# A dense-graph loop in halves, row transfers of 112 and 13 partitions, gathers up front and a fourth weight slot, in a graph and expert network on one core

## The chip, the core and the metric

One core of a Trainium2 chip runs the whole program. The metric is the device time of one execution in microseconds (us). "Before" was run three times: 1927.92 us in the median, 1922.19 to 1930.46. One further execution was recorded by the hardware profiler; all rows below are from it.

## The reference, cut to what matters

The state `x` has 1250 nodes (rows) and 768 features. Four residual blocks follow one another, each behind a layer norm:

```python
x = x + gcn_block(layernorm(x))        # 32-wide low-rank adapter, two GCN layers
x = x + switch_moe(layernorm(x))       # 16 experts of 64 tokens, 768 -> 384 -> 768
x = x + gat_block(layernorm(x))        # 8 heads of 96, elu, then 1 head of 768
x = x + expert_attention(layernorm(x)) # 3 causal attentions, gated
```

The graph has 41,250 weighted edges `(src, dst, edge_weight)`, sorted by `dst`. `switch_moe` gives each token to the expert with the largest router probability; an expert takes 64 tokens at most, and a token without a place keeps its normed row instead of an expert's result. The block then adds router probability times that row.

## The kernel before, in words

**Layout.** The rows are 10 tiles of 125 nodes, since 10 x 125 = 1250, so nearly every tensor of rows has 125 partitions. Each stage is a block in which the five engines run their own instruction streams, tied by semaphores; the next block begins when all have ended. In order: a layer norm with transposes (`norm_and_turn`, lines 106 to 177, with the load of `x` at line 2168 beside it), `dense_graph`, `gcn`, `route_norm`, `route`, `experts`, a norm, the two GAT layers, a norm, `expert_attention`.

**The load of x.** SP issues five DMAs of 750 KB, each of two tiles (125 partitions x 2 x 768 x 4 bytes). DVE takes the statistics of a pair once its semaphore has 16, then means, reciprocals and the first pass of the norm; PE transposes, and ACT copies the transposed tiles out (L160).

**`dense_graph`.** It turns the edge list into two dense 1250 x 1250 matrices: `MT` (weights, f32) and `CT` (edge counts). The edges stand in 330 chunks of 125 (one edge to a partition). The matrices are made in 50 windows of 25 destination columns. For each window the program knows the first and the last chunk that touches it (`limits`, read from SBUF into registers), and loops over these chunks four at a time (`GR = 4`). For a chunk g the engines build one-hot matrices in bf16:

- `A[g, 3]`, 125 x 128: one where the column is the edge's source within its tile (DVE, L378).
- `G[g]`, 125 x 250: one where the column is the edge's source tile and its destination within the window (DVE, L380, against `key`, the edge's number minus the window's start).
- `A[g, 0..2]`: `A[g, 3]` times the three bf16 parts of the weight. DVE makes part 0 of three chunks in four (L383), ACT part 1, every other part 2 and one part 0 (L481), POOL every other part 2 (L300).

PE multiplies each `A[g, i]` with `G[g]` into a PSUM bank (L446), four products a chunk, behind waits per chunk on DVE, ACT and every other time POOL. A matmul with zeros opens the window's bank (L436), another closes it (L450); ACT copies the bank to `MT` and `CT` (L489). Every window here has 7 or 8 chunks, so each takes two turns of four. DVE, ACT and POOL each copy the scalars of the next four chunks first (L372 and L373, L476, L296).

**`route_norm` and `route`.** SP starts the expert weights: the stream has 16 transfers (`STREAM`: for eight pairs of experts a `wi` and a `wo` of 2.36 MB each), held in a ring of `SLOTS = 3` slots; the first three are loaded here, the rest when PE has released a slot. `route` norms the tokens into `XN`, stores `XN` twice in DRAM (`normd` and `eo`, five DMAs of two tiles each, L769), and works out which token goes where; its last DVE instruction is L901. The block ends when the stores have landed.

**`experts`.** POOL gathers the 128 tokens of a pair from `normd` by an indirect DMA (L952) into one of two buffers, three pairs ahead; PE multiplies; DVE copies the result out (L1057); POOL scatters it into `eo` (L963), where tokens without a place still have their normed row. At the end SP (L932) and ACT (L1044) load `eo` back tile by tile into `XN`, and DVE adds it, times the router probability, to `X` (L1060).

**Later stages.** The GAT loads one row per head to all 125 partitions (`load_row`, L1096) and stores and reloads the shift rows (`load_shifts`, L1104). `expert_attention` stores the ten tiles of the result from SP, each when its last sum is done (L1685).

Of the kernel before, what the change touches and what calls it, by code (L numbers as in the profile page):

```python
# [21 lines left out]
N, D = 1250, 768  # L22
# [8 lines left out]
BANKS = 8  # L31

# [51 lines left out]
def norm_and_turn(nc, name, src, dst, out, stat, eps_col, ident, ps, lo=None, src_in=None, consts=None, beside=None):  # L84
# [4 lines left out]
    with ExitStack() as c:  # L89
# [96 lines left out]
def graph_inputs(nc, c, room):  # L186
# [6 lines left out]
         "b1": room[:NT, 4 * D:4 * D + H_GCN], "b2": room[:NT, 5 * D:6 * D],  # L193
# [20 lines left out]
def dense_graph(nc, low, cst, XT, MT, CT, ps):  # L214

    GR = 4
    PACK = 512
    BY_ACT = 2
    with ExitStack() as c:
# [3 lines left out]
        def sem(name):  # L223
# [8 lines left out]
        edge = sb("edge", [EPC, NC_E + GR, 5])  # L232
        wrest = sb("wrest", [EPC, NC_E])
        mine = sb("mine", [EPC, GR, 5])
        key = sb("key", [EPC, GR])
        act_edges, pool_edges = sb("act_edges", [EPC, GR, 5]), sb("pool_edges", [EPC, GR, 5])
# [14 lines left out]
        A = sb("A", [EPC, GR, 4, 128], BF16)  # L251
        G = sb("G", [EPC, GR, T * WIN], BF16)

# [3 lines left out]
        hot_one, hot_dve, hot_act, hot_pool, used, win_done, win_out = (  # L257
            sem("hot_one"), sem("hot_dve"), sem("hot_act"), sem("hot_pool"), sem("used"), sem("win_done"), sem("win_out"))
        copied, copied_act, copied_pool = sem("copied"), sem("copied_act"), sem("copied_pool")
# [13 lines left out]
        def count(eng, r):  # L273

            return eng.snap(r, min_val=0, max_val=NWIN * (NC_E + GR))

        @block.gpsimd
        def _(pool):
# [10 lines left out]
            pool.sem_inc(hot_pool, 1)  # L289
            begun = counter(pool, "begun_pool")  # L290
            with pool.Fori(0, NWIN) as w:
                first, end = limits(pool, w)
                with pool.Fori(first, end, GR) as ch:
                    at = count(pool, begun)
                    pool.wait_ge(hot_pool, at + 1)
                    nc.gpsimd.tensor_copy(pool_edges[:], edge[:, bass.ds(ch, GR), :]).then_inc(copied_pool, GR)  # L296
                    pool.wait_ge(copied_pool, at + GR)
                    for g in range(0, GR, 2):
                        pool.wait_ge(used, at + (g + 1))
                        nc.gpsimd.tensor_scalar(A[:, g, 2, :], lo_iota[:], pool_edges[:, g, 0:1], pool_edges[:, g, 4:5],  # L300
# [1957 lines left out]
```

## Time and profile before

| | us |
|---|---|
| median of three runs | 1927.92 |
| profiled execution, its own time | 1926.13 |
| span of its instructions | 1924.9 |
| `dense_graph`'s loop over windows | 296.4 of it |

TensorE's mean granted clock over the span was 0.919. PE was busy for 79% of the span, DVE for 59%, ACT for 33% and POOL for 18%; 106.31 MB were moved by DMA. In an instruction row stand, in order, the line, engine, operation, output and inputs with their shapes and the number of instructions; behind the bar the busy time in us, the mean duration of one in ns, and the idle time of the engine just before them with what ended it. Busy time is a union: where instructions of one engine overlap it is less than their number times the mean. In a row of the timeline the start and the duration in us come first, and idle time and its releaser stand at the end in brackets. Rows of windows give each engine's busy time and its instructions, PEclk (TensorE's granted clock, 1.00 is full), the mean busy share of the 16 DMA engines, and GB/s.

### The profile page before, as it was taken

The page shows a single profiled execution, that of the slowest core. Times are in us where ns is not written, and L with a number is a line of the kernel's source. Part 1 is how long each engine was busy: PE and PEld are TensorE (multiplying, and loading weights), DVE is VectorE, ACT ScalarE, POOL GpSimd, SP SyncE. Part 2 cuts the span into 40 slices and gives each one's busy share as a digit, 9 for nine tenths or more (in the row PEclk, how much of TensorE's full clock was granted, in tenths as well). Part 3 has the DMA queues.
Part 4 walks back from the last instruction along what each step waited for, and adds up shares of the span by engine and source line. Part 5 has one row for each costly group of instructions (what it writes and reads, how often), then busy time and mean ns, then how long its engine had stood idle before and what let it go on. Part 6 is the DMA issues. An engine that isn't in the chain of part 4 may idle for free. (4 is left out here: it accounts for less than half of the span.)

```text
span 1924.9 us, 28160 instructions
## 1 busy us (share of the span) xinstructions
PE 1525.6 (79%) x8595; PEld 1123.4 (58%) x8596; DVE 1127.9 (59%) x2715; ACT 626.1 (33%) x1575; POOL 352.5 (18%) x428
## 2 busy tenths in 40 slices
PE   3788888889935761696188887999987999999997
PEld 2344444576534320453187776455545888888886
DVE  3788988835572102599999997342123654254254
ACT  2599999500020100410155555130002222122122
POOL 0366666330020110000000000300004510310300
PEclk9899999989955896798599998999998999999998
DMA  4000000100153893222012201100002100100111
GB/s 137 1 0 0 0 0 0 41 0 27 64 201 121 316 392 135 70 61 78 0 39 42 53 27 50 22 26 1 0 1 66 36 17 1 50 17 1 33 41 41
DMA packets 77402, 106.31 MB, mean 55 GB/s; under 512 B 31676, under 2 KB 56377, under 8 KB 76195
## 3 DMA queue, kind: packets, MB, share of 16 engines
q1 hardware_dynamic: 75389, 96.97, 15.7%
q0 software_dynamic: 1280, 6.29, 0.9%
q10 hardware_dynamic: 650, 1.92, 0.3%
q8 instruction: 56, 0.92, 0.2%
q14 instruction: 27, 0.21, 0.0%
HBM read 90.33 MB, written 14.85 MB: 55 GB/s over the span
## 5 line engine op out<-in xcount | busy, mean ns | idle before, releaser
L1357 PE MATMUL ps<-B,gat_room 125*125 125x97 f32 x1600 | 195.1, 278 | 88.8 <-DVE gat_room L1317 88.8
L1357 PEld LDWEIGHTS ps<-B,gat_room 125*125 125x125 f32 x1600 | 182.3, 190 | 102.0 <-DVE gat_room L1317 99.6
L446 PE MATMUL ps<-g_G,g_A 125*128 125x250 bf16 x1600 | 212.3, 271 | 26.1 <-ACT g_A L481 9.3
L481 ACT ACTIVATE g_A<-g_A,g_act_edges 125x128 bf16<-125x128 bf16 x700 | 224.1, 390 | 9.6 <-DVE g_A L378 3.8
L446 PEld LDWEIGHTS ps<-g_G,g_A 125*128 125x128 bf16 x1600 | 132.5, 97 | 107.1 <-issue 56.1
L300 POOL TENSOR_SCALAR g_A<-g_lo_iota,g_pool_edges 125x128 bf16<-125x128 int16 x200 | 171.1, 858 | 70.8 <-PE ps L446 63.4
L1312 ACT ACTIVATE gat_room<-gat_room,g_scol 125x1250 f32<-125x1250 f32 x80 | 106.9, 1338 | 102.9 <-DVE gat_room L1306 102.9
L1122 DVE CUSTOM_DVE_ANT_0 g_junk<-g_srow,MN 125x1250 bf16<-125x1250 f32 x90 | 131.5, 1461 | 9.1 <-DMA g_srow<-ald 6.2
L1306 DVE SCALAR_TENSOR_TENSOR gat_room<-g_ab,g_scol 125x1250 f32<-125x1250 f32 x80 | 121.1, 1514 | 2.0 <-PE ps L1357 1.6
L1317 DVE SCALAR_TENSOR_TENSOR gat_room<-gat_room,CT 125x1250 f32<-125x1250 f32 x80 | 116.7, 1459 | 1.4 <-ACT gat_room L1312 1.3
L380 DVE TENSOR_SCALAR g_G<-g_key_iota,g_key 125x250 bf16<-125x250 int16 x400 | 115.5, 289 | 0.0
L1698 POOL CAST a_wh<-a_raw 128x768 fp32r<-128x768 f32 x24 | 23.6, 983 | 497.8 <-PE ps L1728 250.8
L378 DVE TENSOR_SCALAR g_A<-g_lo_iota,g_mine 125x128 bf16<-125x128 int16 x400 | 101.8, 254 | 4.2 <-PE ps L446 0.6
L383 DVE TENSOR_SCALAR g_A<-g_lo_iota,g_mine 125x128 bf16<-125x128 int16 x300 | 95.1, 317 | 0.0
L1726 PE MATMUL ps<-xh,a_wh 128*128 128x500 f32 (+1 forms) x216 | 77.4, 358 | 3.1 <-DVE a_qkl L2096 3.1
L1299 PE MATMUL ps<-gat_room,B 128*125 128x384 f32 x240 | 79.4, 494 | 0.0
L1299 PE MATMUL ps<-gat_room,A 128*125 128x384 f32 x240 | 77.7, 486 | 0.0
L1727 PE MATMUL ps<-xl,a_wh 128*128 128x500 f32 (+1 forms) x216 | 77.1, 357 | 0.0
L1728 PE MATMUL ps<-xh,a_wl 128*128 128x500 f32 (+1 forms) x216 | 77.1, 357 | 0.0
L1208 POOL MEMSET A<- 125x10 f32 x1 | 0.1, 115 | 408.5 <-POOLq L1510 408.5
L156 ACT ACT_TABLE_LOAD x3 | 3.8, 1283 | 201.4 <-PEq L1450 127.6
L1462 PE MATMUL ps<-A,MN 125*125 125x385 f32 (+1 forms) x200 | 67.1, 486 | 0.0
(343 smaller groups left out, 3073.1 us busy)
## 6 DMA issues: line engine op xcount, KB each, us to landing
expert_w<-in_L_ffn_wi_dram SPq DMA_DIRECT2D x16, 1152.0 KB, 13.2
expert_w<-in_L_ffn_wo_dram SPq DMA_DIRECT2D x16, 1152.0 KB, 13.9
g_ab<-abd SPq DMA_DIRECT2D x9, 1220.7 KB
g_srow<-ald SPq DMA_DIRECT2D x9, 610.4 KB
c_fold_w<-in_L_gnn_W_dram SPq DMA_DIRECT2D x12, 384.0 KB, 4.7
gat_room<-in_L_gnn_W_dram SPq DMA_DIRECT2D x4, 1152.0 KB, 6.5
a_raw<-in_L_ffn_Wqk_dram SPq DMA_DIRECT2D x12, 384.0 KB, 3.5
X<-in_x_dram SPq DMA_DIRECT2D x5, 750.0 KB
```

Of the source, the lines that this page charges most:

```text
L300: nc.gpsimd.tensor_scalar(A[:, g, 2, :], lo_iota[:], pool_edges[:, g, 0:1], pool_edges[:, g, 4:5], ALU.is_equal, ALU.mult).then_inc(hot_po ...
L378: nc.vector.tensor_scalar(A[:, g, 3, :], lo_iota[:], mine[:, g, 0:1], None, ALU.is_equal).then_inc(hot_one, 1)
L380: last = nc.vector.tensor_scalar(G[:, g, :], key_iota[:].rearrange("p a w -> p (a w)"), key[:, g:g + 1], None, ALU.is_equal)
L383: last = nc.vector.tensor_scalar(A[:, g, 0, :], lo_iota[:], mine[:, g, 0:1], mine[:, g, 2:3], ALU.is_equal, ALU.mult)
L446: last = nc.tensor.matmul(sums[:, off:off + T * WIN], A[:, g, i, :], G[:, g, :], start=False, stop=False, skip_group_check=True)
L481: last = nc.scalar.activation(A[:, g, part, :], A[:, g, 3, :], ACT.Copy, scale=act_edges[:, g, part + 2:part + 3])
L1122: nc.vector.tensor_tensor_reduce(out=rows["junk"][:], in0=rows["srow"][:, h % SRING, :], in1=MN[:, t, :], scale=1.0, scalar=-BIG, op0=ALU. ...
L1299: last = nc.tensor.matmul(ps[:NT, 4 + i % 4, 0:HALF], XT[:, k, t * NT:(t + 1) * NT], w[:, k, h * HALF:(h + 1) * HALF], start=(k == 0), sto ...
L1306: nc.vector.scalar_tensor_tensor(dst, rows["ab"][:, h % 2, 0, :], rows["scol"][:, 0, s, h:h + 1], rows["ab"][:, h % 2, 1, :], ALU.add, ALU ...
L1312: nc.scalar.activation(P, P, ACT.Exp, bias=rows["scol"][:, 1, s, h:h + 1]).then_inc(x_done, 1)
L1317: nc.vector.scalar_tensor_tensor(P, P, 2.0, ct, ALU.min, ALU.mult).then_inc(p_done, 1)
L1357: last = nc.tensor.matmul(ps[:NT, bank, at:at + C + 1], P[:, i % PR, t * NT:(t + 1) * NT], hx[:, s, h, :], start=(s == 0 and t % GO == 0), ...
```

## The change

1. The dense loop takes eight chunks a turn, in two halves of four (`HALF_GR`). DVE makes the one-hots of four chunks with one `tensor_tensor` on 16-bit operands, against scalars that are stored twice side by side (so that the last dimension is a pair); it makes `A[.., 3]`, `G`, and parts 0 and 1. ACT makes part 2. POOL makes no parts: it copies the scalars as pairs, two copies a half. PE, DVE and ACT wait once a half. The key is not taken relative to the window; instead `key_iota` is moved on by 25 after each window. `edge` has its five fields outermost, and the closing zero matmul has 2 columns. `G` lies in the part of `room` that the next stage uses later.
2. Transfers of 125 partitions are issued as 112 and 13 (`ROWS`), and their semaphores count to 32.
3. Only `normd` is stored. All eight gathers are issued at once, into `XN`, which has 128 partitions now; POOL waits for all eight before its first scatter, and the results are scattered into `normd` and loaded back from there.
4. The weight ring has four slots; the fourth lies in `room`.

```diff
+ROWS = ((0, 112), (112, 125))
+LANDED = 16 * len(ROWS)
...
-                    dve.wait_ge(src_in[t // 2], 16)
+                    dve.wait_ge(src_in[t // 2], LANDED)
...
-    GR = 4
+    HALF_GR, GR = 4, 8
-    BY_ACT = 2
...
+        def pairs(x):
+            return x.rearrange("p g (m two) -> p g m two", two=2)
+        def pair_for_all(x, m):
+            return x.unsqueeze(2).broadcast_to([EPC, HALF_GR, m, 2])
+        def for_each_chunk(x, m):
+            return x.rearrange("p (m two) -> p m two", two=2).unsqueeze(1).broadcast_to([EPC, HALF_GR, m, 2])
...
+            def fetch(ch, at):
+                for h in range(2):
+                    chunks = bass.ds(ch + h * HALF_GR, HALF_GR)
+                    pool.wait_ge(hot_dve, at * 2 + (h + 1))
+                    nc.gpsimd.tensor_copy(mine[:, h, :, :, :],
+                                          edge[:, 0:3, chunks].unsqueeze(3).broadcast_to([EPC, 3, HALF_GR, 2])).then_inc(copied, 1)
+                    nc.gpsimd.tensor_copy(key[:, h, :, :],
+                                          edge[:, 4, chunks].unsqueeze(2).broadcast_to([EPC, HALF_GR, 2])).then_inc(copied, 1)
...
+            def one_hots(ch, at):
+                for h in range(2):
+                    dve.wait_ge(copied, at * 4 + (2 * h + 2))
+                    dve.wait_ge(used, at * 2 + (h + 1))
+                    one = pairs(A[:, h, 3, :, :])
+                    nc.vector.tensor_tensor(one, for_each_chunk(lo_iota[:], 64), pair_for_all(mine[:, h, 0], 64),
+                                            ALU.is_equal).then_inc(hot_one, 1)
+                    nc.vector.tensor_tensor(pairs(G[:, h, :, :]), for_each_chunk(key_iota[:].rearrange("p a w -> p (a w)"), T * WIN // 2),
+                                            pair_for_all(key[:, h], T * WIN // 2), ALU.is_equal)
+                    dve.wait_ge(hot_one, at * 2 + (h + 1))
+                    for p in range(2):
+                        last = nc.vector.tensor_tensor(pairs(A[:, h, p, :, :]), one, pair_for_all(mine[:, h, 1 + p], 64), ALU.mult)
+                    last.then_inc(hot_dve, 1)
...
+                each_window(dve, w, begun, one_hots)
+                dve.wait_ge(hot_dve, count(dve, begun) * 2 + 2)
+                nc.vector.tensor_scalar(key_iota[:], key_iota[:], float(WIN), None, ALU.add).then_inc(moved, 1)
+                dve.wait_ge(moved, w + 1)
...
+                    for h in range(2):
+                        pe.wait_ge(hot_dve, at * 2 + (h + 3))
+                        pe.wait_ge(hot_act, at * 2 + (h + 2))
+                        for g in range(HALF_GR):
+                            for i in range(4):
+                                off = 256 * (i == 3)
+                                last = nc.tensor.matmul(sums[:, off:off + T * WIN], A[:, h, i, g, :], G[:, h, g, :],
+                                                        start=False, stop=True, skip_group_check=True)
+                        last.then_inc(used, 1)
...
+                for h in range(2):
+                    act.wait_ge(hot_one, at * 2 + (h + 1))
+                    for g in range(HALF_GR):
+                        n = h * HALF_GR + g
+                        last = nc.scalar.activation(A[:, h, 2, g, :], A[:, h, 3, g, :], ACT.Copy, scale=act_edges[:, n:n + 1])
+                    last.then_inc(hot_act, 1)
...
-SLOTS = 3
+SLOTS = 4
...
-                for copy in (normd, eo[0:N, :]):
-                    sp.dma_start(copy.rearrange("(t p) d -> p t d", p=NT)[:, t:t + 2, :], XN[:, t:t + 2, :]).then_inc(stored, 16)
-            sp.wait_ge(stored, 16 * T)
+                for p0, p1 in ROWS:
+                    sp.dma_start(normd[0:N, :].rearrange("(t p) d -> p t d", p=NT)[p0:p1, t:t + 2, :], XN[p0:p1, t:t + 2, :]).then_inc(stored, 16)
+            sp.wait_ge(stored, LANDED * T // 2)
...
-            eng.dma_start(XN[:, t, :], eo[t * NT:(t + 1) * NT, :]).then_inc(bl[t], 16)
+            for p0, p1 in ROWS:
+                eng.dma_start(XN[p0:p1, t, :], normd[t * NT + p0:t * NT + p1, :]).then_inc(bl[t], 16)
...
-            for q in range(3):
-                gather(q)
             for q in range(PAIRS):
-                if q + 3 < PAIRS:
-                    gather(q + 3)
+                nc.gpsimd.indirect_dma_start(out=xg[:, q, :], out_offset=None, in_=normd[0:N, :],
+                                             in_offset=bass.IndirectOffsetOnAxis(ap=tok_i[:, q:q + 1], axis=0)).then_inc(gl[q], 16)
+            for q in range(PAIRS):
+                pool.wait_ge(gl[q], 16)
+            for q in range(PAIRS):
                 pool.wait_ge(dn_out, 2 * q + 2)
```

The loads of `lnw`, of the GAT's rows and shifts, the store of the shifts and the stores of the result are split in the same way, and every wait on a split transfer counts 32.

## Rows read from the trace of the kernel before

**Rows 1.** Windows: the dense loop, the end of route, the middle of experts.

```profile
69.60:366.00 296.40, 242.20 (x1700) 142.20 (x1700) 263.85 (x1300) 269.44 (x899) 194.22 (x300) 0.99 0.00 0
...
559.00:620.00 61.00, 42.47 (x203) 41.52 (x201) 21.51 (x52) 6.47 (x12) 0.00 (x0) 0.50 0.32 126
635.00:730.00 95.00, 69.89 (x414) 31.42 (x414) 11.64 (x22) 10.02 (x22) 11.77 (x12) 0.98 1.00 373
```

**Rows 2.** The page's costliest groups: what ACT, POOL and DVE make in the loop.

```profile
L481 ACT ACTIVATE g_A<-g_A,g_act_edges 125x128 bf16<-125x128 bf16 x700 | 224.1, 390 | 9.6 <-DVE g_A L378 3.8
...
L300 POOL TENSOR_SCALAR g_A<-g_lo_iota,g_pool_edges 125x128 bf16<-125x128 int16 x200 | 171.1, 858 | 70.8 <-PE ps L446 63.4
...
L380 DVE TENSOR_SCALAR g_G<-g_key_iota,g_key 125x250 bf16<-125x250 int16 x400 | 115.5, 289 | 0.0
...
L378 DVE TENSOR_SCALAR g_A<-g_lo_iota,g_mine 125x128 bf16<-125x128 int16 x400 | 101.8, 254 | 4.2 <-PE ps L446 0.6
```

**Rows 3.** Timeline of PE's weight loads over one window, 189 to 197 us.

```profile
189.34 0.10 PEld L450 LDWEIGHTS ps<-g_zero_b 125*128 125x128 bf16 x1
...
191.08 1.61 PEld L446 LDWEIGHTS ps<-g_G,g_A 125*128 125x128 bf16 x16 [0.39 <-issue]
192.92 0.33 PEld L446 LDWEIGHTS ps<-g_G,g_A 125*128 125x128 bf16 x4 [0.23 <-POOL g_A L300]
...
195.21 0.10 PEld L450 LDWEIGHTS ps<-g_zero_b 125*128 125x128 bf16 x1
...
196.53 0.55 PEld L446 LDWEIGHTS ps<-g_G,g_A 125*128 125x128 bf16 x6 [0.38 <-POOL g_A L300]
```

**Rows 4.** DVE's groups by shape: operations that lie near the new ones.

```profile
L71 DVE TENSOR_SCALAR XN<-X,stat 125x768 f32<-125x768 f32 x10 | 13.4, 1415 | 0.0
...
L128 DVE TENSOR_SCALAR B<-X,stat 125x768 f32<-125x768 f32 x10 | 6.1, 678 | 0.1
...
L1547 DVE TENSOR_SCALAR elu_E<-elu_E 128x500 f32<-128x500 f32 x12 | 5.0, 420 | 5.0 <-ACT elu_E L1538 5.0
...
L723 DVE TENSOR_TENSOR X<-X,XN 125x768 f32<-125x768 f32 x5 | 4.4, 953 | 0.0
...
L1547 DVE TENSOR_SCALAR elu_E<-elu_E 128x250 f32<-128x250 f32 x6 | 1.7, 289 | 0.0
...
L888 DVE TENSOR_TENSOR A<-r_rank,r_p 125x640 f32<-125x640 f32 x2 | 1.6, 822 | 0.0
```

**Rows 5.** Timeline of DVE and ACT in the first layer norm.

```profile
9.31 1.94 DVE L114 BATCH_NORM_STATS2 ln_bn<-X 125x6 f32<-125x384 f32 x4 [9.18 <-DMA X<-in_x_dram]
...
35.45 0.50 DVE L120 BATCH_NORM_AGGREGATE stat<-ln_bn 125x2 f32<-125x12 f32 x5
...
36.19 8.08 ACT L160 ACTIVATE A<-ps 128x375 f32<-128x375 f32 x20
```

**Rows 6.** Timeline from route's last instruction to the first gathers (SP, DVE, POOL).

```profile
559.26 0.30 SPq L769 DMA_DIRECT2D normd<-XN  x1
...
611.24 0.17 DVE L901 SCALAR_TENSOR_TENSOR moe_tok_out<-r_tokf,r_empty 128x8 int32<-128x8 f32 x1
...
622.28 1.20 POOL L952 DMA_INDIRECT A<-normd,moe_tok  x1 [63.85 <-remote]
623.79 0.96 POOL L952 DMA_INDIRECT A<-normd,moe_tok  x1 [0.31 <-issue]
```

**Rows 7.** Timeline of the load back in experts (SP, DVE).

```profile
736.45 7.11 SPq L932 DMA_DIRECT2D XN<-eo  x5
...
744.63 1.95 DVE L1060 SCALAR_TENSOR_TENSOR X<-XN,moe_rp,X 125x768 f32<-125x768 f32 x2 [11.57 <-DMA XN<-eo]
...
769.25 1.95 DVE L1060 SCALAR_TENSOR_TENSOR X<-XN,moe_rp,X 125x768 f32<-125x768 f32 x2 [4.21 <-DMA XN<-eo]
```

**Rows 8.** Timeline of DVE: its wait for a row of the GAT.

```profile
884.54 1.46 DVE L1122 CUSTOM_DVE_ANT_0 g_junk<-g_srow,MN 125x1250 bf16<-125x1250 f32 x1 [2.31 <-DMA g_srow<-ald]
```

**Rows 9.** SP's waits: engine, line, releaser, us in total, times, longest.

```profile
SPq L1573 <- DMA out_dram<-X: 7.5, 1, 7.5
```

More of the change, by code:

```diff
@@ L273, in count, with each_window @@
         def count(eng, r):
-            return eng.snap(r, min_val=0, max_val=NWIN * (NC_E + GR))
+            return eng.snap(r, min_val=0, max_val=NWIN * (NC_E // GR + 1))
+        def each_window(eng, w, begun, work):
+            first, end = limits(eng, w)
+            with eng.Fori(first, end, GR) as ch:
+                work(ch, count(eng, begun))
+                eng.reg_add(begun, begun, 1)
+        def pairs(x):
[4 more added lines that the diff above has]
+            return x.rearrange("p (m two) -> p m two", two=2).unsqueeze(1).broadcast_to([EPC, HALF_GR, m, 2])
         @block.gpsimd
@@ L288, in _ @@
             pool.wait_ge(lims, 1)
-            pool.sem_inc(hot_pool, 1)
+            pool.sem_inc(hot_dve, 2)
             begun = counter(pool, "begun_pool")
-            with pool.Fori(0, NWIN) as w:
[L292 to L300, printed above, removed]
-                                                ALU.is_equal, ALU.mult).then_inc(hot_pool, 2)
-                    pool.reg_add(begun, begun, GR)
+            def fetch(ch, at):
[6 more added lines that the diff above has]
+                                          edge[:, 4, chunks].unsqueeze(2).broadcast_to([EPC, HALF_GR, 2])).then_inc(copied, 1)
+            with pool.Fori(0, NWIN) as w:
+                each_window(pool, w, begun, fetch)
         @block.vector
@@ L469, in _, with last_part, last_parts @@
             begun = counter(act, "begun_act")
[L471 to L484 removed]
+            def last_part(ch, at):
+                act.wait_ge(hot_act, at * 2 + 1)
+                nc.scalar.activation(act_edges[:], edge[:, 3, bass.ds(ch, GR)], ACT.Copy).then_inc(copied_act, 1)
+                act.wait_ge(copied_act, at + 1)
+                for h in range(2):
[4 more added lines that the diff above has]
+                    last.then_inc(hot_act, 1)
+            def last_parts(w):
+                each_window(act, w, begun, last_part)
             def copy_out(w, bank):
@@ L916, in experts @@
         hT = room[:, 7 * D:8 * D].rearrange("p (a f n) -> p a f n", a=2, f=3)
-        gl = [sem(f"gl{i}") for i in range(2)]
+        gl = [sem(f"gl{q}") for q in range(PAIRS)]
         st = [sem(f"st{i}") for i in range(2)]
@@ L1684, in _ @@
                 sp.wait_ge(o_out, 2 * T * (E_ATT - 1) + 2 * t + 2)
[L1685 to L1686 removed]
+                for p0, p1 in ROWS:
+                    sp.dma_start(out[t * NT + p0:t * NT + p1, :], X[p0:p1, t, :]).then_inc(stored, 16)
+            sp.wait_ge(stored, LANDED * T)
         @block.gpsimd
```

180 lines of the change are left out of this document (68 added, 112 removed).

## The prediction

> **What bounds the kernel now.** I read first the windows over the stages. The dense loop holds 296.4 us, in which PE is busy for 242.2, DVE for 263.9 and ACT for 269.4 [rows 1]: three engines near 85%, so no single one sets the pace; hand-overs between them do. 50 windows make 5.93 us each, and in one of them PE's weight loads show where it goes [rows 3]: 16 loads in 1.61 us, so 0.101 a product; hand-overs of 0.23 to 0.41 us within the window; and from the closing zero matmul to the next product 1.74 us (189.34 to 191.08) or 1.32 (195.21 to 196.53). The granted clock is 0.99, that is the 2.4 GHz level, so PE's pace is not the clock's.
>
> The second thing is the transfers. While route stores its tokens, the DMA engines are busy for a share of 0.32, 5 of 16, and move 126 GB/s; while experts stream their weights, the share is 1.00 and the rate 373 GB/s [rows 1]. The first have 125 partitions, the second 128. A pair of tiles (750 KB) at 126 GB/s takes 6.1 us, and the load back shows that step: five pairs, the first added at 744.63, the last at 769.25, 6.15 us apart [rows 7].
>
> Then I looked where something waits for such a transfer: the first statistics (9.18 us) [rows 5], the first gather [rows 6], the load back [rows 7], one row of the GAT (2.31 us) [rows 8] and SP's last wait (7.5 us) [rows 9].
>
> **Part 1, the dense loop.** PE keeps its 32 products a window: 32 x 0.101 = 3.2 us. The gap between windows has its register reads, the limits and the opening zero matmul, all of which stay: 1.32 to 1.74, mean 1.53. The first product of each half waits for DVE and ACT; two hand-overs at 0.23 to 0.41 make 0.5 to 0.8. PE's window is then 5.2 to 5.6, and 4.8 if the hand-overs are hidden.
>
> DVE's new operation, a `tensor_tensor` on 16-bit operands, is nowhere in the trace. On f32 it costs (953 - 822)/128 = 1.02 ns an element and 167 ns fixed [rows 4]; a one-source operation (420 - 289)/250 = 0.52 on f32 [rows 4] and (289 - 254)/122 = 0.29 on 16 bits [rows 2]. The one-source price halves with 16 bits, so for two sources I take half of 1.02, 0.52 (rounded up). 512 elements then take 433 ns and 1000 take 687; five of L723 end 0.08 us a piece sooner than their durations add up (4.4 busy for 5 x 0.953) [rows 4], so a half costs 3 x 0.433 + 0.687 - 0.3 = 1.7 us. Two halves, the shift of the key (250 elements of 16 bits, 0.29 [rows 2]) and what DVE now idles a window, (296.4 - 263.9)/50 = 0.65 [rows 1], or a gap like PE's, 1.53, make 4.3 to 5.2. ACT makes 8 parts instead of 14, 8 x 0.32 (224.1/700 [rows 2]) = 2.6 us, where it now spends 4.5; it was the busiest and no longer matters. POOL loses its 171.1 us of parts [rows 2] and keeps copies that are fetched a half ahead.
>
> So PE's floor leads with DVE close behind: I take 5.3, and 50 x (5.3 - 5.93) = **-31**. The ends for the unknown price: at the 16-bit one-source pace (0.29) DVE falls well behind PE and 4.8 is left, -57; at the f32 pace (1.02) a half is 3 x 0.69 + 1.19 - 0.3 = 2.95 us and a window 6.8 (idle 0.65) to 7.7 (1.53), taken as 7.2, +64. I stand at the middle pace, since the nearest pair of rows shows the halving. The edge fields in one piece may save a little of DVE's copies ahead of the loop, but there it waits for PE: 0. The 2-column closing matmul is inside the gap's bound.
>
> **Part 2, 112 and 13 partitions.** 112 is 7 x 16, and what 16 engines carry is shown by the 128-partition loads; with the 13 behind it I take 750 KB / 373 GB/s = 2.0 us a pair in place of 6.15.
>
> Layer norm: the first pair lands at about 9.2, so at 5.1, and the five are in by 13.2. DVE then never waits: from 5.1, statistics 5 x 1.94, aggregates 2 x 0.5 [rows 5], the first pass of the norm for five tiles 3.05 (L128, 6.1 for ten [rows 4]) and about 0.5 of reciprocals give 19.4; ACT's run of 20 copies, which ends the stage, starts near 19.8 instead of 36.19 [rows 5]: **-16** (-12 if PE's transposes or the second copies feed it late, -17 at best).
>
> Load back: it is issued at 736.45, and 744.63 is 2.0 us of latency and one transfer later [rows 7], so the first add begins at 740.6. After that DVE's adds, 0.975 each, take 9.8 us, as long as the transfers (10). The end moves from 771.2 to 750.4: **-21** (-15 if a tile takes 1.5 us). The extra issues, ten more DMAs on SP and ACT, lie within the transfers.
>
> The GAT's wait of 2.31 us [rows 8] is for a transfer of 625 KB, 5.0 us now and 1.7 then: **-2.3**. SP's last wait [rows 9] holds a tile of 384 KB, 3.0 us now and 1.0 then: **-2**. The shift rows, `lnw` and the second GAT's loads end no wait that is on the path: 0, and PE's or DVE's work covers them as it does now.
>
> **Part 3, one copy, all gathers first.** DVE is done with route at 611.41, but the first gather is issued at 622.28 [rows 6]: ten stores of 6.15 us from 559.3 end at 620.8. Five stores split in two end by 570, or by 590 if splitting gave nothing; either way before DVE. The gather then goes out about 1.4 us behind DVE (as it does behind the stores now), at 612.8: **-9.5**. POOL issues eight gathers at 1.5 us [rows 6], 12 us, in a queue that has nothing else; PE waits for the first alone. POOL's new wait for all eight stands ahead of its first scatter, which needs a whole pair of experts computed, 95 us / 6.5 = 14.6 us a pair now [rows 1], behind PE's first input: all have landed by then, so 0.
>
> **Part 4, the fourth slot.** In the 95 us of experts with the DMA full, 13 weight pairs of 2.36 MB, 5 gathers and 7 scatters of 0.39 MB pass: 35.4 MB, which is 373 GB/s x 95. Now one load fewer and no gathers: 31.1 MB, 83.4 us, **-11.5**. PE is busy for 69.9 us of it [rows 1], so it stays below; -8 if PE's waits per pair come up, -12 at best. The fourth load is 6.3 us more in route's norm; the stores that come behind it have some 20 us to spare.
>
> **The sum.** -31 - 16 - 21 - 2.3 - 2 - 9.5 - 11.5 = -93.3. Against the profiled execution's 1926.1 that is 1832.8; the median of the runs stands 1.8 us above that execution, which I leave in the range: **1833**.
>
> **Rivals.** *The 16-bit two-source operation runs at the f32 pace.* Then the loop gives +64 and the rest -62: 1928, with some 22 us to either side (windows of 6.8 and 7.7). For it: no such row exists. Against it: the halving of rows 2 and 4. Chance 0.09, of which 0.05 within the bound of "same", 0.03 slower, 0.01 faster.
>
> *Splitting gives nothing.* The two pieces might together take as long as one 125-partition transfer. Then the terms -16, -21, -2.3 and -2 are gone, and the loop, the store and the slot, -52, are left: 1874. For it: nothing in the rows has 112 partitions. Against it: the share of 0.32 says that 11 engines stand idle in such a transfer, and 128 partitions fill all 16 [rows 1]. Chance 0.06. The Trainium skill, "DMA: Bandwidth & Descriptors", section "Rules for kernel authors", speaks against this change: two transfers to disjoint partition ranges serialize on the same 16 engines, so one should issue one transfer; by that rule the time would be 1874. The trace has no split transfer to test it, only a 125-partition one that does not use the engines.
>
> *POOL's fetch is kept out while DVE works (slower).* L71 took 1415 ns while L128, of the same shape, took 678 [rows 4], and the first ran beside POOL's adds; so DVE and POOL can hold each other up. Part 1 makes every DVE operation of the loop a two-source one, and POOL's two copies a half must fit between them. If they can't, they come one after the other with DVE; a POOL instruction in this loop takes 0.858 us [rows 2], so a half is 1.7 + 1.7 and a window 6.8 + 0.29 + 0.65 to 1.53, 7.7 to 8.6, say 8.0: +104, and with the rest -62 the kernel is at 1968. It decides once a window is over 5.93 + 62/50 = 7.2 us, that is when the fetch adds over 1.2 us to a half. Against it: the fetch is a half ahead, and has DVE's whole other half to be done in. Chance 0.07. The Trainium skill, "SBUF — State Buffer", section "SBUF: two separate sides", states it as a rule: DVE with two SBUF inputs and a GpSimd operation that reads SBUF hold one port pair in turn, each for a whole instruction. By that rule a copy waits for one DVE operation at most, so its own price lies between none and this rival's.
>
> **How the numbers follow.** The forecast as worked out has 0.78. Its own range is 1805 (loop -57, the rest at best) to 1862 (loop at 5.6 us, -16, layer norm, load back and slot at their weak ends). The range 1805 to 1880 adds the case without splitting, and leaves out the two others, 0.16. Runs of this kernel lie within 0.4% of one another, so 0.5%, 9.6 us, is about what can be told from no change. Faster: 0.78 + 0.06 + 0.01 = 0.85. Same: 0.05. Slower: 0.03 + 0.07 = 0.10.
>
> **What would show it.** Right: windows 5.3 us apart; DVE's 512- and 1000-element operations at 0.43 and 0.69 us; a DMA share near 1 during the load of `x` and ACT's 20 copies from about 20 us; the first gather within 2 us of DVE's last instruction in route; the full-DMA part of experts near 83 us; the load back done in 14 us. Wrong: 0.69 and 1.19 us for DVE's operations (first rival), a share of 0.3 with both pieces (second), copies of POOL near a microsecond with DVE waiting for them (third).

## The result, and the profile after

The changed kernel took 1825.34 us in the median of four runs (1815.4 to 1826.64), against 1928.03 before: 0.946 of the time, 95% interval 0.9421 to 0.95. The forecast was 1833, range 1805 to 1880. The profiled execution took 1824.62 us, span 1823.4; before, 1926.13 and 1924.9.

The first and last rows of the lines that bound each stretch, in the two timelines, give where the 101.5 us went:

| stretch | before | after | difference | forecast |
|---|---|---|---|---|
| start to the loop's first product | 72.1 | 60.8 | -11.3 | -16 |
| loop, first to last product | 293.8 | 247.7 | -46.1 | -31 |
| to the first store of the tokens | 193.4 | 193.9 | +0.6 | 0 |
| to route's last DVE instruction | 52.1 | 48.7 | -3.4 | 0 |
| to the first gather | 10.9 | 1.1 | -9.8 | -9.5 |
| to the last scatter | 112.0 | 102.3 | -9.7 | -11.5 |
| to the last add of the load back | 36.9 | 21.1 | -15.8 | -21 |
| to the end | 1153.7 | 1147.7 | -6.0 | -4.3 |

The sum came out 8 us better than forecast because the loop gained 15 more and the split transfers 8 less (-33.1 for -41.3, first row and last two: -16 and -21 and -4.3); route's 3.4 were in no term.

Windows of the changed kernel over the load of x, the loop, route and experts, columns as in [rows 1]:

```profile
0.50:20.00 19.50, 1.51 (x8) 1.54 (x9) 9.72 (x24) 1.59 (x2) 1.70 (x8) 1.00 0.92 216
60.80:308.50 247.70, 193.35 (x1699) 162.03 (x1699) 172.81 (x444) 158.74 (x543) 54.76 (x194) 0.99 0.00 0
...
502.00:552.00 50.00, 39.50 (x203) 38.54 (x202) 21.64 (x52) 6.47 (x12) 0.00 (x0) 0.53 0.25 77
552.30:654.60 102.30, 79.47 (x456) 36.22 (x456) 12.76 (x24) 11.00 (x24) 15.60 (x16) 0.93 0.91 335
```

The load of x has the DMA engines busy for 0.92, but moves 216 GB/s where full engines moved 373 [rows 1]. In the loop PE is busy for 78%, DVE for 70%, ACT for 64%: still no engine is full.

Its groups in the loop, where [rows 2] and [rows 4] had only neighbours of them:

```profile
L501 ACT ACTIVATE g_A<-g_A,g_act_edges 125x128 bf16<-125x128 bf16 x400 | 127.7, 390 | 87.3 <-DVE g_A L392 87.2
...
L398 DVE TENSOR_TENSOR g_A<-g_A,g_mine 125x512 bf16<-125x512 bf16 x200 | 74.9, 414 | 0.0
...
L394 DVE TENSOR_TENSOR gat_room<-g_key_iota,g_key 125x1000 bf16<-125x1000 int16 x100 | 67.4, 674 | 0.0
...
L392 DVE TENSOR_TENSOR g_A<-g_lo_iota,g_mine 125x512 bf16<-125x512 int16 x100 | 42.1, 421 | 73.3 <-issue 68.3 <-PE ps L460 3.0 <-POOL g_key L318 2.0
```

The new operations took 421, 414 and 674 ns; 433 and 687 were forecast. ACT waits for DVE's first one-hot 87 us, and that instruction waits 68 us for nothing that the profile shows.

One window in DVE's timeline and in that of PE's weight loads:

```profile
188.75 0.43 DVE L392 TENSOR_TENSOR g_A<-g_lo_iota,g_mine 125x512 bf16<-125x512 int16 x1 [1.42 <-issue]
189.10 0.67 DVE L394 TENSOR_TENSOR gat_room<-g_key_iota,g_key 125x1000 bf16<-125x1000 int16 x1
189.69 0.75 DVE L398 TENSOR_TENSOR g_A<-g_A,g_mine 125x512 bf16<-125x512 bf16 x2
190.36 0.41 DVE L392 TENSOR_TENSOR g_A<-g_lo_iota,g_mine 125x512 bf16<-125x512 int16 x1
...
192.07 0.23 DVE L404 TENSOR_SCALAR g_key_iota<-g_key_iota 125x250 int16<-125x250 int16 x1
193.72 0.42 DVE L392 TENSOR_TENSOR g_A<-g_lo_iota,g_mine 125x512 bf16<-125x512 int16 x1 [1.42 <-issue]
```

```profile
188.97 0.10 PEld L471 LDWEIGHTS ps<-g_zero_b 125*128 125x128 bf16 x1
189.07 0.10 PEld L469 LDWEIGHTS ps<-g_zero_b 125*128 125x128 bf16 x1
190.60 3.33 PEld L460 LDWEIGHTS ps<-gat_room,g_A 125*128 125x128 bf16 x32 [1.44 <-ACT g_A L501]
193.94 0.10 PEld L471 LDWEIGHTS ps<-g_zero_b 125*128 125x128 bf16 x1
```

A window is 4.97 us (188.75 to 193.72): DVE's two halves 1.6 each, the shift of the key, and 1.42 us of turn-over, in which it makes no one-hots. PE takes its 32 products in one run of 3.33 us. From the closing zero matmul (188.97) to the next product are 1.63 us, and in 1.44 of them PE waits for ACT, which waits for DVE. Hand-overs inside the window are gone.

PE's gap is still as long as before, but it holds something else. Before, the zero matmul that opens the next window was loaded 1.26 us behind the closing one, at 189.34 [rows 3], and the profile shows nothing that it waited for:

```profile
190.60 0.10 PEld L436 LDWEIGHTS ps<-g_zero_b 125*128 125x128 bf16 x1 [1.17 <-issue]
```

(In every second window the profile names ACT's copy of the bank there instead.) Now it follows after 0.10 (188.97 to 189.07). Over 49 turns, closing to opening went from 1.04 us to 0.11 on average, opening to first product from 0.49 to 1.50. The changed code issues the opening matmul ahead of reading the window's limits, where the kernel before read them first; no run separates that from the waits once a half. In the loop's first turn, where the one-hots lay ready, the whole gap is 0.13 us:

```profile
65.80 0.10 PEld L471 LDWEIGHTS ps<-g_zero_b 125*128 125x128 bf16 x1
...
65.93 1.81 PEld L460 LDWEIGHTS ps<-gat_room,g_A 125*128 125x128 bf16 x16
```

The transfers: DVE in the first layer norm (answers to [rows 5]), then the load back (to [rows 7]).

```profile
6.66 1.94 DVE L116 BATCH_NORM_STATS2 ln_bn<-X 125x6 f32<-125x384 f32 x4 [6.54 <-DMA X<-in_x_dram]
9.83 1.94 DVE L116 BATCH_NORM_STATS2 ln_bn<-X 125x6 f32<-125x384 f32 x4 [1.23 <-DMA X<-in_x_dram]
13.18 1.02 DVE L116 BATCH_NORM_STATS2 ln_bn<-X 125x6 f32<-125x384 f32 x2 [1.41 <-DMA X<-in_x_dram]
```

```profile
661.55 1.95 DVE L1079 SCALAR_TENSOR_TENSOR X<-XN,moe_rp,X 125x768 f32<-125x768 f32 x2 [8.20 <-DMA XN<-normd]
...
673.73 1.95 DVE L1079 SCALAR_TENSOR_TENSOR X<-XN,moe_rp,X 125x768 f32<-125x768 f32 x2 [0.78 <-DMA XN<-normd]
```

Pairs land 3.2 us apart where 2.0 were forecast, so DVE still waits for each; ACT's 20 copies begin at 24.25 and not at 19.8. The load back is issued at 656.73 and its last add ends at 675.68, so it takes 19 us, where it took 35 before and 14 were forecast.

SP's last wait (to [rows 9]), and DVE's waits for the GAT's rows before (of which [rows 8] shows one) and after:

```profile
SPq L1595 <- DMA out_dram<-X: 1.9, 1, 1.9
DVE g_junk L1122 <- DMA g_srow<-ald: 6.2, 2, 3.9
DVE g_junk L1144 <- DMA g_srow<-ald: 1.9, 1, 1.9
```

### The profile page after: what moved, and what is told of

It is laid out like the page before. It is cut to its first block and busy times, and to the rows that moved or that the text cites. A ratio compares the mean times of both kernels' runs of the same rounds, so it can differ in the third digit from the quotient of the medians.

```text
span 1823.4 us, 24872 instructions
## 1 busy us (share of the span) xinstructions
PE 1476.0 (81%) x8595; PEld 1138.2 (62%) x8596; DVE 1037.9 (57%) x1865; ACT 516.9 (28%) x1225; POOL 214.4 (12%) x328
## 5 line engine op out<-in xcount | busy, mean ns | idle before, releaser
L460 PE MATMUL ps<-gat_room,g_A 125*128 125x250 bf16 x1600 | 181.7, 271 | 56.8 <-ACT g_A L501 56.8
L460 PEld LDWEIGHTS ps<-gat_room,g_A 125*128 125x128 bf16 x1600 | 152.4, 98 | 87.4 <-ACT g_A L501 71.6
L501 ACT ACTIVATE g_A<-g_A,g_act_edges 125x128 bf16<-125x128 bf16 x400 | 127.7, 390 | 87.3 <-DVE g_A L392 87.2
L392 DVE TENSOR_TENSOR g_A<-g_lo_iota,g_mine 125x512 bf16<-125x512 int16 x100 | 42.1, 421 | 73.3 <-issue 68.3
L398 DVE TENSOR_TENSOR g_A<-g_A,g_mine 125x512 bf16<-125x512 bf16 x200 | 74.9, 414 | 0.0
L394 DVE TENSOR_TENSOR gat_room<-g_key_iota,g_key 125x1000 bf16<-125x1000 int16 x100 | 67.4, 674 | 0.0
L1321 PEld LDWEIGHTS ps<-gat_room,B 128*125 128x125 f32 x240 | 45.8, 191 | 33.0 <-issue 1.7
L1321 PEld LDWEIGHTS ps<-gat_room,A 128*125 128x125 f32 x240 | 45.8, 191 | 33.0 <-issue 1.7
L2119 DVE SCALAR_TENSOR_TENSOR a_qkl<-ps,a_bqk,a_qkh 128x500 fp32r<-128x500 f32 (+1 forms) x30 | 19.3, 649 | 78.5 <-ACT a_qkh L1967 78.5
```

What stands on the lines that cost most here:

```text
L398: last = nc.vector.tensor_tensor(pairs(A[:, h, p, :, :]), one, pair_for_all(mine[:, h, 1 + p], 64), ALU.mult)
L460: last = nc.tensor.matmul(sums[:, off:off + T * WIN], A[:, h, i, g, :], G[:, h, g, :], start=False, stop=True, skip_group_check=True)
L501: last = nc.scalar.activation(A[:, h, 2, g, :], A[:, h, 3, g, :], ACT.Copy, scale=act_edges[:, n:n + 1])
L1321: last = nc.tensor.matmul(ps[:NT, 4 + i % 4, 0:HALF], XT[:, k, t * NT:(t + 1) * NT], w[:, k, h * HALF:(h + 1) * HALF], start=(k == 0), sto ...
```

## The experiments

Each result is the median of its runs; "before" ran beside them on the same chip and had medians of 1924 to 1929 us.

**The loop by itself.** The kernel before, with `dense_graph` taken whole from the changed one, and the piece of `room` that it uses:

```diff
-         "b1": room[:NT, 4 * D:4 * D + H_GCN], "b2": room[:NT, 5 * D:6 * D],
+         "b1": room[:NT, 4 * D:4 * D + H_GCN], "b2": room[:NT, 5 * D:6 * D], "spare": room[:, 6 * D:8 * D],
```

> The kernel before with the new dense loop and nothing else of the change. Theory (the parts add up as the two traces show them by stretch): the loop from its first to its last product shrinks from 293.8 to 247.7 us, so the kernel takes 1928 - 46 = 1882 us, within 4. Rival (the loop gains because it has less company from other parts, or part of it is given back in the graph convolution behind it): 1890 us or more, with windows longer than the 4.97 us of the changed kernel.

1881.45 us, 0.9766 (0.9735 to 0.9798). From its first to its last product the loop took 247.7 us (69.87 to 317.55), as in the changed kernel. The theory holds: nothing of it is given back in the graph convolution behind it (193.5 us to the first store of the tokens, 193.4 before). The last stretch, from the load back to the end, was 3.1 us longer in this profile than before; why is open. Its first product came 2.3 us sooner than before (69.87 for 72.12), so a little of the changed kernel's first row is `dense_graph`'s.

**Whole transfers.**

```diff
-ROWS = ((0, 112), (112, 125))
+ROWS = ((0, NT),)
...
```

> The changed kernel with every transfer of 125 partitions whole again. Theory (the split made the layer norm's head, the load back and the tail shorter): 11 + 16 + 6 us are lost, 1825 + 33 = 1858 us, within 4, with the load back's adds 6.15 us apart again for each pair; the first gather stays within 2 us of route's last DVE instruction, since five whole stores of 6.15 us end 20 us earlier. Rival (the split gives nothing by itself): 1825 us.

1849.49 us (1841.33 to 1855.8), 0.9585 (0.9538 to 0.9632), less than the 1854 to 1862 expected. Its profiled execution took 1855.06, with a span 30.4 us above that of the changed kernel's and route as long (48.8 us for 48.7). ACT's copies began at 36.35 us, the load back went back to its old step, and the first gather stayed early:

```profile
561.66 0.17 DVE L924 SCALAR_TENSOR_TENSOR moe_tok_out<-r_tokf,r_empty 128x8 int32<-128x8 f32 x1
...
562.94 1.16 POOL L974 DMA_INDIRECT XN<-normd,moe_tok  x1 [50.70 <-remote]
...
675.47 1.95 DVE L1079 SCALAR_TENSOR_TENSOR X<-XN,moe_rp,X 125x768 f32<-125x768 f32 x2 [11.36 <-DMA XN<-normd]
681.69 1.95 DVE L1079 SCALAR_TENSOR_TENSOR X<-XN,moe_rp,X 125x768 f32<-125x768 f32 x2 [4.28 <-DMA XN<-normd]
```

Adds 6.2 us apart, the gather 1.1 us behind DVE. The split is worth 24 us by the medians and 30 by the profiles, nearly all in the layer norm's head (9.0), the load back (15.6) and the tail (4.1).

**Three slots.**

```diff
-SLOTS = 4
+SLOTS = 3
```

> The changed kernel with three weight slots. Theory (experts are bound by the bytes that pass while they run): one more load of 2.36 MB at 380 GB/s, 6 us longer, 1831 us. Rival (the first pairs' start or PE sets the length now): 1825 us, within 2.

1828.82 us (1816.16 to 1831.25), too wide to tell 6 us by itself. The stretch tells it: from the first gather to the last scatter 108.5 us instead of 102.3, +6.2, the time of one load. The remaining 3.5 of experts' 9.7 are put down to the gathers by subtraction; no run tried them apart.

**The tokens stored twice again,** in pieces:

```diff
...
-                for p0, p1 in ROWS:
-                    sp.dma_start(normd[0:N, :].rearrange("(t p) d -> p t d", p=NT)[p0:p1, t:t + 2, :], XN[p0:p1, t:t + 2, :]).then_inc(stored, 16)
+                for copy in (normd[0:N, :], second):
+                    for p0, p1 in ROWS:
+                        sp.dma_start(copy.rearrange("(t p) d -> p t d", p=NT)[p0:p1, t:t + 2, :], XN[p0:p1, t:t + 2, :]).then_inc(stored, 16)
...
```

> The changed kernel with the tokens stored twice again, the second time into a tensor that nobody reads, all in pieces of 112 and 13. Theory (either half of the change hides the stores: ten split stores of some 3.3 us end before DVE is done with route): 1825 us, within 2, and the first gather within 2 us of DVE's last instruction. Rival (the second copy had to go): 5 us or more above the changed kernel, with the first gather late by that.

1815.62 us (1808.26 to 1821.19), below the 1825 expected, and the gather 1.1 us behind DVE's last instruction, as in the changed kernel:

```profile
536.68 0.17 DVE L926 SCALAR_TENSOR_TENSOR moe_tok_out<-r_tokf,r_empty 128x8 int32<-128x8 f32 x1
...
537.97 1.16 POOL L976 DMA_INDIRECT XN<-normd,moe_tok  x1 [38.07 <-remote]
```

So dropping the copy and splitting the store each hide the stores alone; together they buy the same 9.8 us once. That it was quicker than the changed kernel was not its doing: its DVE was done with route 36.1 us after the first store, not 48.7, at a higher granted clock (0.74 for 0.53; more of that below).

**The changed kernel again,** as a yardstick for three runs on the same chip (scalars one at a time, the shift a window ahead, 120 and 5):

> The changed kernel itself, as the yardstick for the three others on one chip: 1825 us, within 10 (its four runs went from 1815 at a mean granted clock of 0.932 to 1827 at 0.926).

1815.93 us (1809.02 to 1824.01). Two runs at a mean clock of 0.935 took 1809, two at 0.926 took 1823 and 1824. In the profile, of the first kind, route's stretch took 36.1 us.

**Scalars one at a time.**

```diff
-            return x.rearrange("p g (m two) -> p g m two", two=2)
+            return x
-            return x.unsqueeze(2).broadcast_to([EPC, HALF_GR, m, 2])
+            return x[:, :, 0:1].broadcast_to([EPC, HALF_GR, 2 * m])
-            return x.rearrange("p (m two) -> p m two", two=2).unsqueeze(1).broadcast_to([EPC, HALF_GR, m, 2])
+            return x.unsqueeze(1).broadcast_to([EPC, HALF_GR, 2 * m])
```

> The changed kernel with the scalars read one at a time (the last dimension of that operand has step zero) instead of as pairs. Theory (DVE takes the 16-bit pace only where the scalar stands as a pair): operations of 512 and 1000 elements at the f32 pace, some 0.69 and 1.19 us instead of 0.42 and 0.67, so 2 x (3 x 0.27 + 0.52) = 2.7 us a window more, 50 windows, 1825 + 133 = 1958 us. Rival (16-bit operands alone are enough): 1825 us and the same durations.

1953.25 us (1950.09 to 1956.21), slower than the kernel before (1.0124, 1.0101 to 1.0147). DVE's groups in the loop:

```profile
L398 DVE TENSOR_TENSOR g_A<-g_A,g_mine 125x512 bf16<-125x512 bf16 x200 | 128.4, 682 | 0.0
...
L394 DVE TENSOR_TENSOR gat_room<-g_key_iota,g_key 125x1000 bf16<-125x1000 int16 x100 | 119.7, 1197 | 0.0
L392 DVE TENSOR_TENSOR g_A<-g_lo_iota,g_mine 125x512 bf16<-125x512 int16 x100 | 68.9, 689 | 71.7 <-issue 62.6 <-PE ps L460 7.2 <-POOL g_key L318 2.0
```

The same types, read one scalar at a time, take the f32 pace: the pair is what halves the price. Per element (1197 - 689)/488 = 1.04 ns, and with pairs (674 - 421)/488 = 0.52. The Trainium skill, "VectorE: DVE Perf Modes", section "What auto-detection actually checks", says that the two-element mode asks for 16-bit tensors with a step of one in all of them; the two runs agree with it.

**The shift a window ahead.** Two counting rows, taken in turn; at a window's end the one that this window didn't read is moved on by 50:

```diff
...
-            with dve.Fori(0, NWIN) as w:
-                each_window(dve, w, begun, one_hots)
-                dve.wait_ge(hot_dve, count(dve, begun) * 2 + 2)
-                nc.vector.tensor_scalar(key_iota[:], key_iota[:], float(WIN), None, ALU.add).then_inc(moved, 1)
-                dve.wait_ge(moved, w + 1)
+            dve.sem_inc(moved, 1)
+            with dve.Fori(0, NWIN // 2) as w2:
+                for b in range(2):
+                    dve.wait_ge(moved, w2 * 2 + (b + 1))
+                    each_window(dve, w2 * 2 + b, begun, lambda ch, at: one_hots(b, ch, at))
+                    dve.wait_ge(hot_dve, count(dve, begun) * 2)
+                    nc.vector.tensor_scalar(key_iota[:, 1 - b], key_iota[:, 1 - b], 2.0 * WIN, None, ALU.add).then_inc(moved, 1)
```

> The changed kernel with two copies of the key's counting row, the one not in use moved on by 50 a window earlier, so that DVE waits for no shift at the end of a window. Theory (DVE's own turn-over, 1.42 us of 4.97 in which it waits for nothing but its shift and its registers, sets the window): the window falls to between 4.2 and 4.8, where PE's 3.3 us of products and its gap of 0.9 to 1.5 take over, 8 to 38 us less than the changed kernel. Rival (PE's gap, which the prediction put first, already sets it): no change.

1805.03 us (1803.33 to 1805.66), 0.9353 (0.9335 to 0.9371). The loop took 227.6 us, windows of 4.55: 20 less than the changed kernel's, where 8 to 38 were expected. The kernel's median is only 11 below the yardstick's. Its route took 51.9 us in the profile, at a granted clock of 0.50, and the mean clock of all four runs (0.924 to 0.926) is that of the yardstick's two longer ones. DVE's turn-over was smaller, not gone:

```profile
189.21 0.22 DVE L408 TENSOR_SCALAR g_key_iota<-g_key_iota 125x250 int16<-125x250 int16 x1
190.55 0.43 DVE L393 TENSOR_TENSOR g_A<-g_lo_iota,g_mine 125x512 bf16<-125x512 int16 x1 [1.12 <-POOL g_key L319]
```

The edit did less than its name says: the row that is moved on at a window's end is the one that the next window reads, so the next window's first wait was for the shift that had just been issued. Of the 0.42 us that a window became shorter 0.30 are turn-over (1.42 to 1.12); which of its waits gave them no run tells.

**The shift at the start of a window,** behind the reading of the limits (the edit is against the run above):

```diff
...
+                    first, end = limits(dve, w2 * 2 + b)
                     dve.wait_ge(moved, w2 * 2 + (b + 1))
-                    each_window(dve, w2 * 2 + b, begun, lambda ch, at: one_hots(b, ch, at))
-                    dve.wait_ge(hot_dve, count(dve, begun) * 2)
+                    dve.wait_ge(hot_dve, count(dve, begun) * 2 + 2)
                     nc.vector.tensor_scalar(key_iota[:, 1 - b], key_iota[:, 1 - b], 2.0 * WIN, None, ALU.add).then_inc(moved, 1)
+                    with dve.Fori(first, end, GR) as ch:
+                        one_hots(b, ch, count(dve, begun))
+                        dve.reg_add(begun, begun, 1)
```

> As iota_ahead, but the shift for the next window stands at the start of a window, behind the reading of the limits, so that DVE's registers are read while its last operations run and the first one-hots wait for no shift. With iota_ahead a window took 4.55 us: DVE's two halves 3.2, the shift 0.22 and 1.12 us in which the copy of POOL that the profile names as releaser had been done for 0.77 us; it still waited there for the shift just issued. Theory (that wait and the registers are the rest of DVE's turn-over): windows of 3.9 to 4.3 us, 12 to 32 us less, 1773 to 1793 us. Rival (PE's hand-over and its own gap set 4.55): 1805 us.

1775.48 us (1762.58 to 1779.5), 0.9206 (0.9178 to 0.9233): the quickest version, ahead of both kernels. Its loop took 196.6 us, windows of 3.93. DVE's timeline, then PE's weight loads:

```profile
188.22 0.23 DVE L408 TENSOR_SCALAR g_key_iota<-g_key_iota 125x250 int16<-125x250 int16 x1
188.67 0.42 DVE L393 TENSOR_TENSOR g_A<-g_lo_iota,g_mine 125x512 bf16<-125x512 int16 x1 [0.23 <-PE ps L466]
```

```profile
186.16 0.10 PEld L475 LDWEIGHTS ps<-g_zero_b 125*128 125x128 bf16 x1
186.74 3.33 PEld L466 LDWEIGHTS ps<-gat_room,g_A 125*128 125x128 bf16 x32 [0.48 <-ACT g_A L507]
190.08 0.10 PEld L477 LDWEIGHTS ps<-g_zero_b 125*128 125x128 bf16 x1
...
190.52 0.54 PEld L466 LDWEIGHTS ps<-gat_room,g_A 125*128 125x128 bf16 x6 [0.23 <-ACT g_A L507]
```

DVE idles 0.23 us in place of 1.42 and now waits for PE. Between two windows PE loads its next product's weights 0.44 us after the closing matmul's (190.08 to 190.52), in other turns up to 0.70, 0.56 on average; in the changed kernel it was 1.63, with the same code for PE. So that gap was mostly not PE's own. The shift and the reading of the limits moved together here; no run tells what each is worth.

**120 and 5.**

```diff
-ROWS = ((0, 112), (112, 125))
+ROWS = ((0, 120), (120, 125))
```

> The changed kernel with the pieces at 120 and 5 partitions. In the changed kernel a 3072-byte packet of the split loads takes 186 to 203 ns on average, of the whole ones 127; pairs of tiles land 3.2 us apart and not 2.0. Theory (the 13 engines of the second piece crowd on the last partitions): fewer such packets, 130 to 150 ns each, some 3 us less in the layer norm and 4 in the load back, 1818 us. Rival (any second piece costs that, or fifteen engines lose what the shorter piece gives): 1825 us or more, packets at 190 ns.

1827.88 us (1823.03 to 1830.02), 12 above the yardstick's median, 4 to 5 above its two runs at 0.926, and its own clock was 0.924 to 0.927. Both signs of the theory failed: packets of the load of x took 206 ns on average, pairs came 3.8 us apart (7.65, 11.48, 15.25) and in the load back 3.6 on average (663.29 to 677.76 for four steps).

**The last partitions first.**

```diff
...
+                            rows_of_x = ins["x"].rearrange("(t p) d -> p t d", p=NT)
+                            sp.dma_start(X[112:NT, :, :], rows_of_x[112:NT, :, :]).then_inc(x_in[0], 16)
                             for i in range(T // 2):
-                                for p0, p1 in ROWS:
-                                    sp.dma_start(X[p0:p1, 2 * i:2 * i + 2, :],
-                                                 ins["x"].rearrange("(t p) d -> p t d", p=NT)[p0:p1, 2 * i:2 * i + 2, :]).then_inc(x_in[i], 16)
+                                sp.dma_start(X[0:112, 2 * i:2 * i + 2, :], rows_of_x[0:112, 2 * i:2 * i + 2, :]).then_inc(x_in[i], 16)
```

> The changed kernel, but the load of x begins with the last 13 partitions of all ten tiles in one transfer, and the five pairs follow with 112 partitions each. Theory (the packets slow down because the second pieces run between the first ones): the pieces of 112 then take 121 to 130 ns a packet, pairs land 2 us apart after a first one some 1.3 us later, and the loop's first product comes 2 to 4 us sooner than the 59 to 61 us of the changed kernel. Rival (112 partitions on 16 engines are slow by themselves once several transfers are queued): packets of 180 to 200 ns as before, pairs 3 us apart, no gain.

1817.12 us (1810.94 to 1827.94); pairs 2.8 us apart (10.01, 12.79, 15.58) behind a first one at 10.01 and not 6.66, and the loop's first product at 61.2. The window of its load:

```profile
0.50:20.00 19.50, 0.00 (x0) 0.00 (x0) 7.87 (x21) 1.59 (x2) 1.70 (x8) 1.00 0.94 201
```

Busy engines at 201 GB/s again, packets of 228 ns: the rival is nearer. Pieces of 112 alone did not flow at 373 GB/s. Why is open: experts' transfers of 128 partitions did, and a load of x with 128 was not tried.

**TensorE kept busy in the route's norm.**

```diff
+    def keep_busy(pe):
+        for _ in range(100):
+            nc.tensor.matmul(ps[:, 0, 0:128], ident[:], ident[:], start=True, stop=True)
...
```

> The changed kernel with 100 matmuls of the identity by itself on TensorE during the route's norm, where TensorE has no work (their sums are read by nobody). In five profiles the time from the first store of the tokens to route's last DVE instruction was 48.7 to 52.2 us where the granted clock was at its half level for 82 us or more from the route's norm to the experts, and 36.1 in the two where it was full for 17 us of them. Theory (the clock in route sets its length and the scatter of the runs, and it is low because TensorE idles before): full level through the route, 36 us or less, and all runs at 1808 us or below. Rival (route's own work lets the clock fall whatever was before): 48 us or more, and runs spread over 1809 to 1826 as they do.

1823.48 us (1809.4 to 1823.86): four runs near 1823.6, two near 1809.6. Windows of the route's norm and of route, of this kernel and then of the yardstick:

```profile
471.00:498.00 27.00, 18.90 (x168) 18.71 (x168) 25.83 (x41) 9.98 (x22) 12.22 (x11) 0.92 1.03 357
498.00:551.00 53.00, 42.64 (x203) 41.69 (x201) 21.68 (x52) 6.47 (x12) 0.00 (x0) 0.50 0.24 74
```

```profile
471.00:500.00 29.00, 0.13 (x1) 0.13 (x2) 27.82 (x46) 9.98 (x22) 12.16 (x11) 0.53 0.99 340
500.00:537.00 37.00, 27.25 (x204) 26.29 (x204) 21.98 (x52) 6.46 (x12) 0.00 (x0) 0.73 0.35 105
```

The clock stayed up in the norm (0.92, the 2.4 GHz level nearly throughout), and fell to 0.50, the 1.2 GHz level, for all of route; the yardstick idled in the norm and had 0.73 in route. The rival holds: this work ahead of route did not keep the clock up in it.

**The two together.** The counting row moved on a window ahead, and the matmuls in the norm.

> The two together: the counting row moved on a window ahead, and TensorE kept busy in the route's norm. Theory (they touch different stages and add up): 20 us less in the loop and 13 to 16 less in the route than the changed kernel at its low clock (1825), 1789 us, within 5. Rival (the clock in route is not to be held by that): 1805 us, as with the counting row alone.

1805.69 us (1802.94 to 1807.2), like the counting row alone, where 1789 was expected. The rival again: route took 51.9 us in the profile.

## Why the prediction was right

The time lay in the range and the sign was the likeliest. Each of the four parts gave a gain, but the loop's term and those of the split transfers were off in opposite directions, and that these cancel in part is luck.

**The price of the new operation** was right: half of the f32 pace, 0.52 ns an element, shown by the rows and, with its cause, by the unpaired run. Had it not held, the first rival would have come: that run's loop took 377.8 us, 84 above the loop before, where +64 was taken.

**The loop's term** was mis-sized, -46 for -31. In the prediction's own sum the step that failed is the hand-overs within a window: they were counted at 0.5 to 0.8 us and came to nothing, because the second half was ready by the time PE had done the first. The other two terms came out: 3.33 us of products for 3.2, a gap of 1.63 for 1.53. But that the gap was 1.63 is luck. The prediction says that its register reads "stay" and that PE leads; the part up to the opening matmul went from 1.04 to 0.11 us, and what fills the gap instead is a wait for DVE's turn-over, passed on by ACT. DVE's window, given as 4.3 to 5.2, measured 4.97. That DVE led is shown by the two runs that shortened its turn-over and nothing of PE's: windows of 4.55 and 3.93.

**Splitting** was right as a mechanism (whole transfers lost it again, and the second rival with them) and too large in size: 750 KB took 3.2 us, not 2.0. The step "what 16 engines carry is shown by the 128-partition loads" failed. Hence -15.8 for -21, near the weak end (-15). In the head ACT's copies began 11.9 us sooner for 16.4 forecast (36.19 [rows 5] to 24.25); of that, 9.0 reached the loop's first product (69.78 with whole transfers, 60.80), and up to 12.4 in other profiles with the same load (57.4). A share near 1 during the load of `x` did come (0.92), but not the rate that the prediction took to go with it. The Trainium skill's rule ("DMA: Bandwidth & Descriptors", "Rules for kernel authors") against two transfers to disjoint partition halves gives as its reason that both halves run on all 16 engines anyway and names one transfer of 128 partitions as the better way; a transfer of 125, at a share of 0.32 [rows 1], is not that case, and the 1874 that the prediction drew from it did not come. The same page, section "Why a DMA increments its semaphore by 16 and not by 1", says that a transfer uses the largest number of engines up to 16 that divides its slowest dimension. The traces agree with that: a share of 0.32 for 125 [rows 1], of 0.92 for 112 with 13.

**The store** (-9.8 for -9.5) was right, and so was that the split isn't needed for it; the run with two copies adds that dropping one isn't either.

**The fourth slot and the gathers** (-9.7 for -11.5) were right in the main: 6.2 us by the slot, where one load of 2.36 MB at 373 GB/s gives 6.3; the 3.5 that are left for the gathers are less than the 5.3 of five gathers at that rate, and were not tried apart.

**The tail** (-6.0 for -4.3) is near by luck. The end behind the last store's issue shrank by 5.1 us (9.7 to 4.6), and SP's last wait by 5.6, where 2 was forecast; probably the tiles ahead of the last one no longer queue, which no run shows by itself. DVE's waits for the GAT's rows shrank by 4.3 us, where 2.3 was forecast from one of the two, but up to the last store's issue the stretch is only 0.9 us shorter: most of that gain did not reach the end.

**Route's -3.4** had no term. Its granted clock was 0.53 in the changed kernel's profile, against 0.50 [rows 1], and at 0.73 the stretch took 36.1 us; the change has no part in it that the runs show.

**POOL's fetch,** the third rival, did not decide: DVE's first one-hots waited 2.0 us for it in 100 halves. But DVE does keep POOL waiting; POOL's timeline in the changed kernel:

```profile
190.78 0.64 POOL L318 CAST g_key<-g_edge 125x8 int16 x1
...
192.35 0.19 POOL L318 CAST g_key<-g_edge 125x8 int16 x1
```

The same copy took 0.64 us beside DVE's long operation (0.67) and 0.19 between windows. The run with unpaired scalars, whose long operation takes 1.20 us, shows what it waits for:

```profile
187.21 1.20 DVE L394 TENSOR_TENSOR gat_room<-g_key_iota,g_key 125x1000 bf16<-125x1000 int16 x1
...
187.31 1.15 POOL L318 CAST g_key<-g_edge 125x8 int16 x1
```

The copy grows with DVE's operation: in both profiles, all of the long copies (47 and 49) end 0.05 us behind it. The Trainium skill, "SBUF — State Buffer", "SBUF: two separate sides", has the two take turns, each for a whole instruction; the traces agree for the copy. The price stayed low, the 2.0 us above: the copies are fetched a half ahead.

## What to carry to other kernels

An engine's idle time at a turn of the loop is a bound for its own work there only if nothing that it waits for is late: in the changed kernel, DVE's 1.42 us of register reads and of a wait for its own shift passed through ACT into PE's "gap", and moving the shift and the reads to where their result isn't needed at once took another 51 us off the loop (247.7 to 196.6). A gap that keeps its length after a change can still have changed its cause: ask again what ends it. A scalar that is stored twice kept a 16-bit two-source operation at half the price an element (0.52 ns for 1.04). Transfers of 125 partitions left DMA engines idle (a share of 0.32), and splitting them helped; but read the rate of the pieces, not only the busy share of the engines.

## What was not expected of the hardware

Busy DMA engines aren't full ones: 3072-byte packets took 188 to 228 ns on average in the split loads of the three variants (share 0.92 and 216 GB/s in the changed kernel), 123 to 128 in whole transfers and in the experts' stream; neither another split nor another order mended it. Small packets of the graph's inputs, which pass beside the load of `x`, don't explain it: with the last partitions first fewer of them passed in that window (375 under 512 bytes for 1106), and the rate was 201 GB/s; the load back, without them, had 188 ns.

Route ran at the 1.2 GHz level though PE was busy for most of it (39.5 of 50 us at 0.53, 42.6 of 53 at 0.50), and in some executions of the same kernel at 0.73. That is some 14 us between runs (1809 and 1824), more than several of the change's terms; keeping PE busy before it did not decide it, and what does is open.
